# Transposes moved from TensorE to DMA in a gated cross attention and attention kernel, with value products per group

**Profiler page.** One profiled execution on the slowest core, in us unless ns is written; L12 is line 12 of the kernel. 1 busy time (PEld: TensorE's weight loads), 2 busy tenths in 40 slices (PEclk: granted clock), 3 DMA queues, 4 the chain that ended last, 5 costly groups with the idle time before them and its releaser, 6 DMA issues.

```text
span 498.1 us, 10649 instructions
## 1 busy us (share of the span) xinstructions
PE 441.2 (89%) x3342; PEld 375.2 (75%) x3358; DVE 382.8 (77%) x1190; ACT 239.6 (48%) x613; POOL 233.5 (47%) x319
## 2 busy tenths in 40 slices
PE   0289998898777899999999999999999999678994
PEld 0156676575665799999999999999999998567884
DVE  5876669776366877787787887778777787885997
ACT  2035655453112554645655556555655547455451
POOL 5945809710236626635645445446356331233642
PEclk9999999999779999999999999999999999979999
DMA  8100000200024333253253342352342340000011
GB/s 285 35 1 3 2 1 3 86 1 1 6 46 98 82 112 83 65 149 82 49 143 84 80 123 76 79 147 63 84 131 58 85 109 20 1 1 0 2 44 42
DMA packets 20145, 31.93 MB, mean 64 GB/s; under 512 B 6160, under 2 KB 8336, under 8 KB 20112
## 3 DMA queue, kind: packets, MB, share of 16 engines
q1 hardware_dynamic: 16192, 22.83, 18.4%
q10 hardware_dynamic: 3920, 8.69, 5.8%
HBM read 13.68 MB, written 1.05 MB: 30 GB/s over the span
## 4 chain that ended last, share of the span: by engine, by line
PE 68%; DVE 24%; issue 4%; POOL 1%; DMA 1%; ACT 1%; SPq 0%; DVEq 0%; POOLq 0%
PE bank L1199 35%; PE bank L1279 5%; PE bank L1242 5%; PE bank L1270 4%; DVE yacc L1034 3%; PE bank L1241 3%; PE bank L1280 3%; PE bank L1152 2%; DVE yacc L1043 2%; PE bank L1119 2%; DVE nxm L813 2%; PE bank L1137 2%; PE bank L1097 1%; PE bank L1135 1%; DVE small L646 1%
## 5 line engine op out<-in xcount | busy, mean ns | idle before, releaser
L404 POOL TENSOR_TENSOR room<-room,qk_room 128x512 f32<-128x512 f32 x64 | 82.4, 1287 | 107.1 <-DMA qk_room<-qk_room 107.0
L545 ACT ACTIVATE probs<-sm,nm 128x128 f32<-128x128 f32 (+1 forms) x128 | 57.4, 450 | 115.5 <-DVE nm L920 115.5
L1199 PE MATMUL bank<-hH,qk_parts 128*128 128x512 f32 x256 | 82.2, 403 | 0.0
L843 DVE SCALAR_TENSOR_TENSOR qk_room<-bank,qk_bias,cst_sb 128x512 f32<-128x512 f32 x64 | 48.0, 750 | 37.6 <-PE bank L1199 36.2
L1199 PE MATMUL bank<-hL,qk_parts 128*128 128x512 f32 x128 | 63.1, 493 | 6.5 <-DVE room L843 5.7
L1199 PEld LDWEIGHTS bank<-hH,qk_parts 128*128 128x128 f32 x256 | 49.6, 194 | 10.2
L843 DVE SCALAR_TENSOR_TENSOR room<-bank,qk_bias,cst_sb 128x512 f32<-128x512 f32 x64 | 47.6, 744 | 0.0
L1199 PE MATMUL bank<-woH,o_parts 128*128 128x256 f32 x256 | 46.5, 280 | 0.0
L813 DVE TENSOR_REDUCE nxm<-bank 128x2 bf16<-128x512 f32 (+1 forms) x48 | 32.6, 688 | 12.4 <-PE bank L1120 11.8
L503 ACT ACTIVATE probs<-bank 128x512 f32<-128x512 f32 x48 | 28.5, 596 | 25.7 <-PE bank L1137 25.0
L1199 PE MATMUL bank<-woL,o_parts 128*128 128x256 f32 x128 | 38.5, 301 | 1.1 <-DVE o_parts L908 1.1
(11 more groups left out here) (198 smaller groups left out, 1230.4 us busy)
## 6 DMA issues: line engine op xcount, KB each, us to landing
qk_room<-qk_room SPq DMA_DIRECT2D x128, 128.0 KB, 2.3
stg<-in_wqkv ACTq DMA_DIRECT2D x6, 768.0 KB, 4.6
stge<-in_we ACTq DMA_DIRECT2D x7, 256.0 KB, 3.3
stg<-in_wqkv SPq DMA_DIRECT2D x2, 768.0 KB, 6.2
stgo<-in_wo ACTq DMA_DIRECT2D x6, 256.0 KB, 3.6
x_sb<-in_x SPq DMA_DIRECT2D x4, 256.0 KB, 6.1
out_y<-yacc SPq DMA_DIRECT2D x4, 256.0 KB, 2.1
cst_sb<-in_cst SPq DMA_DIRECT2D x1, 520.0 KB, 7.0
```

The costliest lines, as they stand in the source:

```text
L404: pool.tensor_tensor(v, v, qk_sw[:, q, :], ALU.subtract).then_inc(s["rope_done"], 1)
L545: ins = act.activation(PR[:, q, a:e], sm[:, q, a:e], ACT.Exp, bias=nm[:, q, t:t + 1], scale=-1.0, accum_out=rs[:, q, t:t + 1])
L843: return dve.scalar_tensor_tensor(out.rearrange("p (b t) -> p b t", b=2), O_B[q][:, :].rearrange("p (b t) -> p b t", b=2), qk_bias[:, c:c ...
L1199: ins = pe.matmul(outp, l, r, start=(m == 0), stop=(m == n - 1))
```

**Old kernel.**

| what | value |
|---|---|
| median of three runs | 498.89 us |
| profiled execution: its time, its span | 499.9 us, 498.1 us |
| busy over the span: PE, PEld, DVE, ACT, POOL | 89%, 75%, 77%, 48%, 47% |
| chain that ended last, by engine | PE 68%, DVE 24%, issue 4%, POOL 1%, DMA 1%, ACT 1% |
| PE waits of L1270 (turning of probabilities) for DVE L964 | 11.4 us in 10 waits |
| swap DMA `qk_room<-qk_room` (SyncE), x128 | 128 KB, 2.3 us from issue to landing |
| DMA share of the 16 engines, 200 to 250 us | 0.37 |

**Task.**

```python
# x: (4, 256, 256), ctx: (4, 256, 64), all float32
def cross(q, k, v, q_norm_w, k_norm_w, w_out):     # 16 heads of 16, 4 key/value groups
    q, k = rope(rms_norm(q, q_norm_w)), rope(rms_norm(k, k_norm_w))
    scores = einsum('bgnqd,bgkd->bgnqk', qg, k) / sqrt(16)
    attn = softmax(where(causal, scores, -1e30))
    return einsum('bgnqk,bgkd->bgnqd', attn, v) -> heads joined @ w_out.T

def attention(h):                                   # 16 heads of 128
    q, k, v = (h @ wq + bq, h @ wk + bk, h @ wv + bv), split into heads
    q, k = rope(q), rope(k)
    probs = softmax(where(causal, q @ k.T / sqrt(128), min))
    return (probs @ v) -> heads joined @ wo + bo

def ffn(x):
    h = x + attention(layernorm(x))
    return h + moe(layernorm(h))                    # gate softmax, 4 experts, top 2

x = x + tanh(g_xattn) * cross(layernorm(x), ctx, ctx, ...)
x = x + tanh(g_ffn) * ffn(layernorm(x))
```

**Modification.** In the attention the probabilities are no longer turned by three TensorE transposes and copied out of PSUM. GpSimd copies their 32-bit words apart into high and low 16-bit halves (`split`), a DMA transpose issued by SyncE turns both halves, and ScalarE puts them together again. The value products now run four steps after the scores, not two, in alternating PSUM banks; the loop has six draining steps, not four. The programs of SyncE and GpSimd are written out for all steps where a hardware loop was. VectorE does the cosine part of the rotation directly after the sine part, ahead of the normalization. In the cross attention the packed queries and keys are turned by DMA transposes into `qT` and `kT`, so 160 bf16 TensorE transposes, 16 ScalarE and 4 VectorE copies out of PSUM are dropped. The turned scores of a group's second query tile are cut by heads, not by key tile, and the value products of a group are issued together.

```diff
+        probs = sb("probs", [P, 6, 512])
+        halves = sb("halves", [P, 2, 2, 384], U16)
+        turned = sb("turned", [P, 4, 6, P], U16)
...
@@ SyncE
+            def k_turn(b):
+                for t in range(2):
+                    n = XG * (2 * b + t)
+                    sp.dma_start_transpose(kT[:, b, :, t * P:(t + 1) * P], kpack[:, n:n + XG, :, :].rearrange("p g s d -> p (g s d)")).then_inc(s["d_kT"], 16)
+
+            sp.wait_ge(s["kpack_ready"], 1)
+            k_turn(0)
+            for n, (b, X) in enumerate(TURNS):
+                sp.wait_ge(s["qpack_ready"], 2 * b + X + 1)
+                if b:
+                    sp.wait_ge(s["st_pe"], XP * (b - 1) + 6 * (X + 1))
+                for t in range(2):
+                    sp.dma_start_transpose(qT[:, X, t, :, :], qpack[:, X, t, :, :, :].rearrange("p h s d -> p (h s d)")).then_inc(s["d_qT"], 16)
+                if n == 0:
+                    for later in range(1, B):
+                        k_turn(later)
...
                 if unit(i, j, -LEAD):
                     swap(U * i + j + LEAD, j % 2)
-            steps(sp, step)
+                if unit(i, j, 1):
+                    sp.wait_ge(s["b_split"], U * i + j)
+                    if unit(i, j, 5):
+                        sp.wait_ge(s["b_merge"], U * i + j - 4)
+                    sp.dma_start_transpose(turned[:, (j - 1) % 4, :, :], halves[:, 1 - j % 2, :, :].rearrange("p h n -> p (h n)")).then_inc(s[f"d_pt{1 - j % 2}"], 16)
+            unrolled_steps(step)
@@ GpSimd
+            def split(i, j):
+
+                pool.wait_ge(s["b_norm"], U * i + j + 1)
+                if unit(i, j, 2):
+                    pool.wait_ge(s[f"d_pt{j % 2}"], 16 * (4 * i + j // 2))
+                pool.tensor_copy(halves[:, j % 2, :, :], PR[:, j % 2, 0:384].bitcast(U16).rearrange("p (n h) -> p h n", h=2)).then_inc(s["b_split"], 1)
...
                 if more and j < 4:
                     low_qk(j, i + 1)
+                if unit(i, j, 0):
+                    split(i, j)
...
@@ ScalarE
-            q_evac(0, 0, 0)
-            q_evac(0, 0, 1)
...
+                if unit(i, j, 3):
+                    act.wait_ge(s[f"d_pt{1 - q}"], 16 * (4 * i + (j - 3) // 2 + 1))
+                    if unit(i, j, 5):
+                        act.wait_ge(s["b_pv"], T - 4)
+                    act.activation(PTs[:, 1 - q, 0:384].bitcast(U16).rearrange("p (n h) -> p h n", h=2),
+                                   turned[:, (j - 3) % 4, :, :].rearrange("p (h c) n -> p h (c n)", h=2), ACT.Copy).then_inc(s["b_merge"], 1)
...
-                    act.activation(PTs[:, 1 - q, 0:384], bank[2][:, 0:384], ACT.Copy).then_inc(s["b_ptcopy"], 1)
@@ VectorE
-            k_out(0)
             pack(0, 0)
...
                     rope_sin(T + LEAD, q, c, True)
+                    rope_cos(q, c, groups[g])
@@ TensorE
+                    by_keys = PT_B[p % 2][:, :].rearrange("p (k h n) -> p k h n", k=2, h=2)
+                    first = 2 * (z - 1)
+                    for kt in range(2):
+                        pe.matmul(by_keys[:, kt, :, :], kT[:, b, g, kt * P:(kt + 1) * P],
+                                  qT[:, h // 8, 1, h % 8 + first:h % 8 + first + 2, :], start=(kt == 0), stop=False)
...
-            k_turn(0)
-            q_turn(0, 0, 0)
-            k_turn(1)
-            q_turn(0, 0, 1)
-            k_turn(2)
-            k_turn(3)
...
-                if p >= VLAG:
-                    x_values(p - VLAG)
+                if p >= 7 and p % 3 == 1:
+                    x_values((p - 7) // 3)
...
-                if unit(i, j, 1):
-                    pe.wait_ge(s["b_norm"], T)
-                    if unit(i, j, 2):
-                        pe.wait_ge(s["b_ptcopy"], T - 1)
-                    for n in range(3):
-                        ins = pe.transpose(bank[2][:, n * P:(n + 1) * P], PR[:, 1 - q, n * P:(n + 1) * P], ident)
-                    ins.then_inc(s["b_pt"], 1)
-                if unit(i, j, 2):
-                    u = (j - 2) % U
+                if unit(i, j, 4):
+                    u = (j - 4) % U
                     b, r = u // 2, u % 2
-                    pe.wait_ge(s["b_ptcopy"], T - 1)
+                    pe.wait_ge(s["b_merge"], T - 3)
```

More of the change, by code:

```diff
@@ L11 @@
 I32 = mybir.dt.int32
+U16 = mybir.dt.uint16
 ALU = mybir.AluOpType
@@ L178, in piece, with prob_slot @@
             return (g, 0, [4 * g + n for n in range(4)]) if j == 0 else (g, 1, [4 * g + 2 * (j - 1) + n for n in range(2)])
-        def block_of(z):
-            return ((0, 0), (0, 1), (1, 1))[z]
-        M6, M7 = [("Q", 0, 0, 0), ("Q", 0, 0, 1)], [("K", b) for b in range(B)]
-        for b in range(B):
[L187 to L192, removed]
+        def prob_slot(m, z):
+            return probs[:, 3 * (m % 2) + z, :]
+        M7 = [(e, b) for b in range(B) for e in ("PJ", "NT")]
+        m7 = {e: n for n, e in enumerate(M7)}
+        TURNS = [(0, 0)]
+        for b in range(B):
+            TURNS += [(b, 1)] + ([(b + 1, 0)] if b + 1 < B else [])
+        q_turned = {e: 32 * (n + 1) for n, e in enumerate(TURNS)}
         NPX = XP * B
@@ L204, in steps, with unrolled_steps @@
                     step(i, j)
-            for j in range(4):
+            for j in range(6):
                 step(NP, j)
+        def unrolled_steps(step):
+            for T in range(NU + 6):
+                step(*divmod(T, U))
         def unit(i, j, lag):
@@ L222, in head_bias, with value_bank @@
         def head_bias(j):
-            return bv_pair[:, 0 if j >= 2 else 1, j % 2:j % 2 + 1]
+            return bv_pair[:, 0 if j >= 4 else 1, j % 2:j % 2 + 1]
+        def value_bank(j):
+            return bank[2 + j % 2]
         h2T = qk_room[:, :, :].rearrange("p a n -> p (a n)").rearrange("p (k n) -> p k n", k=KT)
@@ L236, in out_bank @@
             return bank[(6, 2)[m % 2] + hf]
-        bank_bf = [bank[n][:, :].bitcast(BF16) for n in (6, 7)]
         block = stack.enter_context(nc.Block())
@@ L326, in prep @@
                 if b:
-                    pool.wait_ge(s["m6_pe"], m6["Q", b - 1, X, 1] + 1)
+                    pool.wait_ge(s["d_qT"], q_turned[b - 1, X])
                 qv = qn[:, :, X * P:(X + 1) * P]
@@ L419, in step @@
                 more = not (isinstance(i, int) and i >= NP - 1)
-                if j == 1 and not (isinstance(i, int) and (i == 0 or i >= NP)):
+                if j == 4 and not (isinstance(i, int) and i >= NP):
+                    if unit(i, j, 8):
+                        pool.wait_ge(s["b_oL"], U * i - 4)
                     head_biases(i, 0)
-                if j == 3 and not (isinstance(i, int) and i >= NP):
-                    if isinstance(i, int) and i == NP - 1:
+                if j == 5 and not (isinstance(i, int) and i >= NP):
+                    if unit(i, j, 8):
                         pool.wait_ge(s["b_oL"], U * i)
@@ L428, in step @@
                     low_qk(j, i + 1)
-                if j == 3 and not (isinstance(i, int) and (i == 0 or i >= NP - 1)):
+                if unit(i, j, 0):
+                    split(i, j)
+                if j == 5 and not (isinstance(i, int) and (i == 0 or i >= NP - 1)):
                     low_o(i)
@@ L436, in step @@
                     pool.tensor_tensor(weL[:, cut], stge[:, :], weH[:, cut].bitcast(F32), ALU.subtract).then_inc(s["we_ready"], 1)
-                if j == 3 and isinstance(i, int) and i == NP - 1:
+                if j == 5 and isinstance(i, int) and i == NP - 1:
                     low_o(i)
@@ L441, in step @@
                     rope_add(U * i + j + LEAD, 32 * (4 * i + (j + LEAD) // 2 + 1), j % 2, c, g)
-            steps(pool, step)
+            unrolled_steps(step)
             def hidden_low2(b):
@@ L491, in oT_evac @@
             def oT_evac(m):
-                act.wait_ge(s["pv_pe"], 3 * m + 3)
+                act.wait_ge(s["pv_pe"], m + 1)
                 if m >= 2:
@@ L498, in x_exp @@
             def x_exp(p):
+                m, z = divmod(p, 3)
                 act.wait_ge(s["st_pe"], p + 1)
-                if p >= 4:
-                    act.wait_ge(s["pv_pe"], p - 3)
-                act.activation(probs[:, p % 4, :], PT_B[p % 2][:, :], ACT.Exp).then_inc(s["s_exp"], 1)
-            q_evac(0, 0, 0)
-            q_evac(0, 0, 1)
+                if m >= 2:
+                    act.wait_ge(s["pv_pe"], m - 1)
+                act.activation(prob_slot(m, z), PT_B[p % 2][:, :], ACT.Exp).then_inc(s["s_exp"], 1)
             for p in range(NPX + VLAG):
@@ L509, in _ @@
                 if p < NPX:
-                    if k in (3, 4):
-                        q_evac(b, 1, k - 3)
                     if k == 8 and b:
                         o_evac(b - 1)
-                    if k in (9, 10) and b + 1 < B:
-                        q_evac(b + 1, 0, k - 9)
                 if TLAG <= p < NPX + TLAG:
@@ L541, in step @@
                     if unit(i, j, 2):
-                        act.wait_ge(s["b_pt"], T - 1)
```

(140 more changed lines are left out.)

22 lines of the change are left out of this document (3 added, 19 removed).

**Forecast.** The prediction took TensorE to set the pace in the attention loop, and priced the cross attention by its work too. It summed 499 - 17 - 11 + 5 = 476 us, with a range of 460 to 495 us.

**After the run.** The edit saved 2.7% of the run time.

The changed kernel takes 485.06 us (median of four runs, 483.56 to 485.79); the kernel before took 498.74 us in the same comparison (496.23 to 500.24). The ratio is 0.9727, with a 95% interval of 0.9681 to 0.9773, so the change takes off 2.7%, or 13.7 us. The profiled execution after has a span of 483.3 us, against 498.1 us.

A forecast was written before the change was run, and what follows sets the result against it.

The forecast's parts named there:

- The loop: Attention loop: three transposes leave each of 64 units, 0.33 us a unit, 21 us in all, of which 17 counted.
- GpSimd's work: Attention loop: with the split added, GpSimd needs some 3.5 of 4.1 us a unit, which still fits.
- The split itself: Attention loop, GpSimd: 768 elements cost about 1.2 us a unit, by 407 ns for 256 elements.
- The end of the loop: After the last units nothing hides the longer way of split, DMA and merge: plus 5 us.
- The cross attention: Cross attention: dropping 160 bf16 transposes frees 16 us of PE; VectorE and waits take some back, leaving 11 us.
- The price: Cross attention: 160 dropped transposes at about 0.1 us each, by weight loads of 98 ns, 16 us of PE.
- The path: Cross attention: PE, busy 28.2 of 30 us, was taken to set the time, so dropped transposes would shorten it.
- The feed: DMA transposes: two more steps of lag should hide their latency, as the swap DMA lands in 2.3 us.
- The way to the slower side: Loop: a DMA transpose holds its queue some 5 us, delaying swaps; step about 5 us, kernel about 525; slower 0.13.

**Why the prediction was right in direction and off mainly in one term.**

**The main cause.** The kernel became 13.7 us faster, from 498.7 to 485.1 us where 476 had been forecast, mainly because three float32 transposes left each of the 64 units of the attention loop, on the engine that sets its pace. The loop went from 270.0 to 254.8 us, and the 4.7 us that the cross attention gave about pay for the 5.1 us more at the loop's end. With three empty transposes for each unit put back into the changed kernel and nothing else altered, the loop took 270.4 us again and the kernel 497.6 us, beside 499.2 us before.

**The loop, said to give 17 of 21 us: the mechanism right, it gave 15.2.** The 0.33 us a unit came out as 0.31 (a step of 4.44 us became 4.13), 19.5 us over 63 steps. The rest was kept back, by the trace, by GpSimd, and not by VectorE, which the prediction named first. The forecast let GpSimd's work fit by its sum over a step, and on average it does (34 of 50 us busy), but its order within a step also counts: one step in eight takes 4.51 us. In it GpSimd first does the split and then the low part of the output weights, and TensorE's next product starts just after that part ends:

```profile
207.07 0.82 POOL L445 COPY halves<-probs 128x768 uint16<-128x768 uint16 x1 [1.14 <-DVE probs L983]
207.85 1.28 POOL L392 TENSOR_TENSOR woL<-stgo,woH 128x512 fp32r<-128x512 f32 x1
```

```profile
208.71 0.38 PE L1268 MATMUL bank<-probs,V 128*128 128x128 f32 x2
209.23 0.36 PE L1194 MATMUL bank<-woL,o_parts 128*128 128x256 f32 x1
```

That is about 0.38 us in each of six rounds, 2.3 us. The first seven steps saved 0.4 us in place of 2.2 (31.8 us before, 31.4 after), with 5.4 us of TensorE's waits between 150 and 200 us for GpSimd's low parts of the weights (L383 and L388). That these weight parts wait for the split is read from the order of the program and the trace; no run took the split alone away. The split itself, estimated at 1.2 us from a cast, took 0.82 us.

**The end of the loop, said to cost 5 us: 5.1, partly by luck.** With the two further steps of lag the last scores are 5.1 us farther from the experts. What grew is TensorE's idle time, from 8.1 to 14.0 us. The stretch from the last scores to the experts, before and after:

```profile
420.70:458.90 38.20, 30.14 (x196) 25.27 (x194) 29.08 (x124) 17.59 (x34) 11.35 (x9) 0.91 0.00 1
```

```profile
400.90:444.10 43.20, 29.24 (x206) 25.13 (x205) 32.71 (x130) 22.86 (x43) 15.13 (x13) 1.00 0.14 32
```

The 5 us had no sum behind them, and this profile had a granted clock of 1.00 where the one before had 0.91. In four other kernels with the changed loop the stretch took 43.8 to 45.9 us at 0.85 to 0.96, one profile each, which is 5.5 to 7.6 us more than before. With the cross attention part alone it was 39.2 us, near the 38.3 of before.

**The cross attention, said to give 11 us: this is the term that was mis-sized.** It gave 4.7 us by the stages of the trace and 5.7 us when it was the only change (495.1 beside 500.9 us). Three steps in it failed:

- The price. The 160 transposes were taken at 0.1 us each by the mean duration of their weight loads, 98 ns, 16 us in all. But these loads overlap the matmuls. The distance is what counts, and the chain of before has eight transposes in 0.45 us, 0.056 us each. The 112 between the first and last scores were 6.3 us, and all 160 were 9.0 us:

```profile
44.57 0.45 PE bank L1076 x8
```

- The path. A busy share of 94% was taken for the bound. With 112 empty transposes put back into the changed kernel it took 485.1 us, as without them, and the stage took 84.9 us, beside 83.5 to 85.2 in three kernels without them. The work had mostly filled time that is idle now.
- The feed. The prediction let the transposes by DMA hide their latency everywhere. In the cross attention there is one room for the turned queries, so that SyncE can issue a transpose only after the last use of the batch before, and TensorE's next scores wait for its landing. The chain of the changed kernel shows one turn of that ring, 4.5 us from the last use (43.89 us) to the landing. Before, a tile took eight transposes of 0.45 us together and a ScalarE copy of 1.02 us. TensorE waited for 0.6 us in this turn and for 3.2 us in all between the first and last scores:

```profile
42.10 0.79 PE bank L1157 x24
42.89 0.21 PE bank L1116
...
43.33 0.22 PE bank L1138 x2
...
43.66 0.23 PE bank L1142 x2
...
43.97 1.23 SPq L277
...
45.24 3.13 DMA qk_room<-q_room
...
48.42 0.23 PE bank L1116
```

The first turn is also late: the transposes of the second half of the first batch's queries stand behind six of later keys, which hold SyncE for 7.93 us. With a second room and those keys put later, first to last score went from 85.2 to 81.0 us and the kernel to 479.5 us. (Beside two other profiles of the same cross attention, at the same granted clock of 0.98, it is 2.5 us.) That this comes near the 476 that were forecast does not bear the forecast out, as it is another kernel. What remains, 81 us against 86 before, goes through VectorE in part.

**The way to the slower side**, a transpose that holds its queue for 5 us, did not come. Those 5 us were worked out from no row; measured were 1.28 us at issue and 2.8 us to landing, with the swap DMAs at 2.4 us.

Not settled is the 2.3 us between the cross attention and the loop. That stretch took 29.6 to 32.7 us in five profiles of kernels with the changed cross attention, one profile each, at granted clocks of 0.89 to 0.94. With the cross attention as before it took 35.0 us at 0.80 and 33.8 us at 0.85, so the clock may be much of it.

**What to carry to other kernels.**

Take work off the engine that sets the pace, and price it by the distance between starts in the timeline or in the chain, not by the mean duration of overlapped instructions. A busy share above 90% isn't yet a bound: in the loop TensorE was busy for 50 of 50 us and the saving came through nearly whole, and in the cross attention, at 94%, putting 6 us of it back did not lengthen the kernel measurably. Work that fits an engine by its sum can still come at the wrong moment within a step. When a step moves to DMA, count the rooms it writes into, because with one room its issue and landing, 4.5 us here, stand between the last use and the next.

**What the runs showed of the hardware.**

A DMA transpose from SBUF to SBUF holds SyncE's sequencer for 1.21 to 2.38 us (median 1.28), against 0.46 us for the swap DMA. Six in a row hold it for 7.93 us:

```profile
25.78 7.93 SPq L268 DMA_TRANSPOSE yacc<-V  x6
```

The packets of the SyncE queue rose from 16,192 to 88,640 and its share of the 16 engines from 18.4% to 40.4%, with hardly any effect on the landing of the swaps (2.3 to 2.4 us).

A VectorE `TENSOR_SCALAR` on SBUF operands can last as long as a GpSimd operation beside it, and which of the two began first seems to decide. The normalization L983 has a median of 0.35 us and took 1.38 us where GpSimd's rotation add had begun 0.05 us earlier:

```profile
252.37 1.38 DVE L983 TENSOR_SCALAR probs<-probs,rs 128x256 f32<-128x256 f32 x1
```

```profile
252.32 1.28 POOL L433 TENSOR_TENSOR room<-room,qk_room 128x512 f32<-128x512 f32 x1
```

Five of its 64 took 1.38 to 1.40 us, each with that add begun just before. Where the add began 0.07 us after it, at 219.25 us, it took 0.34 us:

```profile
219.18 0.34 DVE L983 TENSOR_SCALAR probs<-probs,rs 128x256 f32<-128x256 f32 x1
```

The Trainium skill, Trainium Architecture — The Big Picture, section What this means for kernel authors, says that VectorE and GpSimd share a port pair under an exclusive lock; the rows at 252 us agree, one ending at 253.75 us and the other at 253.60.

The granted clock from 28 to 113 us was 1.00 with the empty transposes in the cross attention and 0.94, 0.98 and 0.98 in three kernels with the same cross attention without them, one profile each. At the lower level of 1.2 GHz, after the 2.1 us wait for the turned queries that ended at 38.3 us, the 512-column matmuls start 0.43 us apart (granted clock 0.57 from 38.3 to 42.3 us), and elsewhere in the stage 0.22 us. The Trainium skill, TensorE: Matmul & The Clock Gate, section Part 4: PE-mode transpose, says that a transpose does not count as the engine being busy in the same way. By that the empty transposes would not have raised the clock. The 1.00 beside 0.94 speaks rather against it, but the profiles without them differ by nearly as much among themselves, so that no run here settles it.
